# Graph attention: three of four windows summed by load, add and return instead of by an accumulating DMA

### What does this kernel compute?

```python
def _L0_gnn_ref(h, src, dst, Wm1, bm1, Wm2, bm2, Wn, bn, num_steps):
    for _ in range(num_steps):                      # 3
        e = jnp.concatenate([h[src], h[dst]], axis=-1)
        e = jax.nn.relu(e @ Wm1 + bm1)
        e = e @ Wm2 + bm2
        m = jax.ops.segment_sum(e, dst, num_segments=n_nodes)
        h = jax.nn.relu(jnp.concatenate([h, m], axis=-1) @ Wn + bn)
    return h

def _L1_gnn_ref(x, edge_index, edge_attr, WQ, WK, WV, WE, ...):
    Q = (x @ WQ).reshape(N, H, dh)                  # 8 heads of 16
    K = (x @ WK).reshape(N, H, dh)
    V = (x @ WV).reshape(N, H, dh)
    Eh = (edge_attr @ WE).reshape(-1, H, dh)
    score = K[src] * Q[dst] * (1.0 / np.sqrt(dh)) * Eh
    s = jnp.exp(jnp.clip(jnp.sum(score, axis=-1), -5.0, 5.0))
    msg = V[src] * s[:, :, None]
    wV = jax.ops.segment_sum(msg, dst, num_segments=N)
    Z = jax.ops.segment_sum(s, dst, num_segments=N)
    h_attn = (wV / (Z[:, :, None] + ATTN_EPS)).reshape(N, D)
    h = batch_norm(x + h_attn, gamma1, beta1)
    ff = jax.nn.relu(h @ W1 + b1) @ W2 + b2
    return batch_norm(h + ff, gamma2, beta2)

x = _layernorm(x + _L0_gnn_ref(x, src, dst, ..., 3), axis=-1)
x = _layernorm(x + _L1_gnn_ref(x, edge_index, edge_attr_128, ...), axis=-1)
```

### What was edited?

In the attention stage, streams 0, 1 and 2 no longer go through accumulating DMAs: SyncE loads their bands of `attn_sums`, VectorE adds them one step later, and ScalarE returns the sums with plain DMAs two steps later. Stream 3 (three chunks) stays accumulated by GpSimd, and its target rows are no longer picked from a window but gathered by an indirect DMA and transposed. SyncE's order in a step becomes offsets, bands, windows, edges; it was windows, edges, offsets. Window base addresses are loaded without the runtime bounds check in all stages (setup clamps them at 0 as well as above), and every block is made with `no_gpsimd_drain=True`.

```diff
-ATTEND_PLAN = Plan(picked=(0, 1, 2, 3), returned_parts=())
+ATTEND_PLAN = Plan(picked=(0, 1, 2), returned_parts=(0, 2))
...
-        block = ctx.enter_context(nc.Block())
+        block = ctx.enter_context(nc.Block(no_gpsimd_drain=True))
...
-        g.bases[0:1, bass.ds((i + b * g.PAIRS) * TILES + first, n)], [eng.engine], min_val=0, max_val=g.N - WINDOW)
+        g.bases[0:1, bass.ds((i + b * g.PAIRS) * TILES + first, n)], [eng.engine], min_val=0, max_val=g.N - WINDOW,
+        skip_runtime_bounds_check_because="setup clamps every base to 0 .. N - WINDOW")
...
+            def ends_of(b, j):
+                source, target = end(b, j, 0), end(b, j, 1)
+                if j not in plan.fetched:
+                    return [source]
+                return [source, (fetched[b][:, plan.fetched.index(j), :], *target[1:])]
...
+            def windowed(sp):
+                def step(i, b, remain=2, with_bands=True):
+                    load_offsets(g, s, sp, 0, i, b, g.near_table, near_offsets, "target_rows_found")
+                    if with_bands:
+                        load_bands(g, s, sp, 0, *ahead(i, b, -4), g.attn_sums, band_of, plan)
                     load_windows(g, s, sp, 0, i, b, g.x1_table, windows, plan)
...
+                    load_edges(i, b, remain)
...
-                    mm = pe.transpose(ps_target[:, j * P:(j + 1) * P], gathered[b][1][:, j, :], g.ident[:, :])
+                    mm = pe.transpose(ps_target[:, j * P:(j + 1) * P], fetched[b][:, plan.fetched.index(j), :], g.ident[:, :])
...
+            def return_sums(i, b):
+                bases = load_bases(g, act, i, b, plan.returned)
+                act.wait_ge(s["bands_added"][b], i + 1)
+                gate(g, act)
+                for j in plan.returned:
+                    table, rows_in = window_result_of(b, j)
+                    act.dma_start(window_of(table, bases[j], b, j), rows_in).then_inc(s["scattered"][b][j], 16)
...
                     if remain > 1:
                         copy_edges(*ahead(i, b, 2))
+                    if not first:
+                        return_sums(i - 1, b)
                     if remain > 0:
                         weigh(*ahead(i, b, 1), 3)
...
+                def add_bands(i, b):
+                    dve.wait_ge(s["result_ready"][b], i + 1)
+                    dve.wait_ge(s["bands_loaded"][b], (i + 1) * 16 * len(plan.returned))
+                    first, cols = round_at(b, first_returned), sum(SPANS[b][j] for j in plan.returned)
+                    sums = window_sums[b][:, first:first + cols, :].rearrange("p c f -> p (c f)")
+                    dve.tensor_tensor(sums, sums, bands[b][:, 0:cols, :].rearrange("p c f -> p (c f)"),
+                                      ALU.add).then_inc(s["bands_added"][b], 1)
...
                         weigh_values(*ahead(i, b, 1))
+                    if not first:
+                        add_bands(*ahead(i, b, -1))
                     if remain > 1:
                         copy_picked(*ahead(i, b, 2))
```

More of the change, by code:

```diff
@@ L459, in _ @@
             dve.wait_ge(ends_converted, 1)
-            dve.tensor_scalar(base_rows[0:G, :], edge_rows_f[0:G, 1, 0:GROUP:P], float(g.N - WINDOW), None,
-                              ALU.min).then_inc(bases_ready, 1)
+            dve.tensor_scalar(base_rows[0:G, :], edge_rows_f[0:G, 1, 0:GROUP:P], float(g.N - WINDOW), 0.0,
+                              ALU.min, ALU.max).then_inc(bases_ready, 1)
             dve.wait_ge(bases_ready, 1)
@@ L869, in gather_and_add_windows, with load_bands @@
         wait_for_scatters(s, pool, b, n_pairs + runs)
-def load_bands(g, s, sp, runs, i, b, table, bands, plan):
+def load_bands(g, s, sp, runs, i, b, table, band_of, plan):
     bases = load_bases(g, sp, i, b, plan.returned)
@@ L878, in load_bands @@
         gate(g, sp)
-        sp.dma_start(bands[b][:, chunks_in_sums(b, j), :].rearrange("p c f -> p (c f)"), window_of(table, bases[j], b, j)
-                     ).then_inc(s["bands_loaded"][b], 16)
+        sp.dma_start(band_of(b, j), window_of(table, bases[j], b, j)).then_inc(s["bands_loaded"][b], 16)
 def return_bands(g, s, act, runs, i, b, bases, window, plan):
@@ L1011, in pass_messages, with band_of @@
         bands = [sb(f"bands{b}", [P, plan.band_chunks, D]) for b in range(2)]
+        def band_of(b, j):
+            return bands[b][:, chunks_in_sums(b, j), :].rearrange("p c f -> p (c f)")
         def window_result_of(b, j):
             return g.sums[k % 2], window_sums[b][:, chunks_in_sums(b, j), :].rearrange("p c f -> p (c f)")
-        block = ctx.enter_context(nc.Block())
+        block = ctx.enter_context(nc.Block(no_gpsimd_drain=True))
         @block.gpsimd
@@ L1052, in step @@
                     if with_bands:
-                        load_bands(g, s, sp, runs, *ahead(i, b, -2), g.sums[k % 2], bands, plan)
+                        load_bands(g, s, sp, runs, *ahead(i, b, -2), g.sums[k % 2], band_of, plan)
                     load_offsets(g, s, sp, runs, i, b, g.near_table, near_offsets, "target_rows_found")
@@ L1062, in windowed @@
                 for b in range(2):
-                    load_bands(g, s, sp, runs, PAIRS - 1, b, g.sums[k % 2], bands, plan)
+                    load_bands(g, s, sp, runs, PAIRS - 1, b, g.sums[k % 2], band_of, plan)
             in_its_form(g, sp, general, windowed)
@@ L1566, in attend @@
         near_offsets = [sb(f"near_offsets{b}", [P, GROUP], I16) for b in range(2)]
-        windows = [sb(f"windows{b}", [P, CHUNKS, D]) for b in range(2)]
-        target_row = [sb(f"target_row{b}", [P, CHUNKS, P]) for b in range(2)]
+        windows = [sb(f"windows{b}", [P, max(plan.pick_chunks, TILES), D]) for b in range(2)]
+        target_row = [sb(f"target_row{b}", [P, max(plan.pick_chunks, TILES), P]) for b in range(2)]
+        fetched = [sb(f"fetched{b}", [P, len(plan.fetched), D]) if plan.fetched else None for b in range(2)]
         spread = [sb(f"spread{b}", [P, CHUNKS, P]) for b in range(2)]
@@ L1576, in attend, with chunks_in_round, round_at @@
         rounds = ((3,), (0, 1), (2,))
-        round_at = (0, 3, 6)
+        first_returned = min(r for r, streams in enumerate(rounds) if streams[0] in plan.returned)
+        def chunks_in_round(b, r):
+            return sum(SPANS[b][j] for j in rounds[r])
+        def round_at(b, r):
+            return sum(chunks_in_round(b, q) for q in range(r))
         def place_of(b, j):
@@ L1583, in place_of, with sums_at, band_of, window_result_of @@
             return r, at
+        def sums_at(b, j):
+            r, at = place_of(b, j)
+            return round_at(b, r) + at
+        bands = [sb(f"bands{b}", [P, CHUNKS - round_at(b, first_returned), AT]) for b in range(2)]
+        def band_of(b, j):
+            at = sums_at(b, j) - round_at(b, first_returned)
+            return bands[b][:, at:at + SPANS[b][j], :].rearrange("p c f -> p (c f)")
+        def window_result_of(b, j):
+            at = sums_at(b, j)
+            return g.attn_sums, window_sums[b][:, at:at + SPANS[b][j], :].rearrange("p c f -> p (c f)")
         ps_turn = ps("ps_turn")
@@ L1610, in _ @@
                 lambda eng: gather_and_add_windows(
-                    g, s, eng, 0, lambda b, j: [end(b, j, e) for e in range(1 + (j in plan.fetched))],
-                    window_result_of, PAIRS, plan))
+                    g, s, eng, 0, ends_of, window_result_of, PAIRS, plan))
         @block.sync
@@ L1632, in load_edges @@
                                  ).then_inc(s["edges_loaded"][b], 16)
-            def load(i, b, windowed, remain=2):
-                if windowed:
-                    load_windows(g, s, sp, 0, i, b, g.x1_table, windows, plan)
[L1637 to L1646, removed]
-                for remain in (1, 0):
-                    load(PAIRS - 1 - remain, 0, windowed, remain)
-                    load(PAIRS - 1 - remain, 1, windowed, remain)
-            in_its_form(g, sp, lambda _: over_pairs(False), lambda _: over_pairs(True))
+            def general(sp):
+                def step(i, b, remain=2):
+                    load_edges(i, b, remain)
+                    load_offsets(g, s, sp, 0, i, b, g.offset_table, offsets, "same_ready")
+                for i in loop(sp, 0, PAIRS - 2):
+                    step(i, 0)
+                    step(i, 1)
+                for remain in (1, 0):
+                    step(PAIRS - 1 - remain, 0, remain)
+                    step(PAIRS - 1 - remain, 1, remain)
@@ new lines, in windowed @@
+            def windowed(sp):
[3 more added lines that the diff above has]
+                        load_bands(g, s, sp, 0, *ahead(i, b, -4), g.attn_sums, band_of, plan)
+                    load_windows(g, s, sp, 0, i, b, g.x1_table, windows, plan)
+                    load_edges(i, b, remain)
+                for i in range(2):
+                    step(i, 0, with_bands=False)
+                    step(i, 1, with_bands=False)
+                for i in loop(sp, 2, PAIRS - 2):
+                    step(i, 0)
```

(33 more changed lines are left out.)

### What did one profiled run look like?

How to read it: one execution, slowest core, us unless ns; L and a number is a source line. 1 busy time by engine, 2 the same in 40 slices (tenths; PEclk the granted TensorE clock), 3 DMA queues, 4 the chain that set the end, 5 groups by cost and what they waited for, 6 DMA issues and landing times. The chain is left out here.

```text
span 4950.7 us, 113756 instructions
## 1 busy us (share of the span) xinstructions
PE 4201.5 (85%) x26286; PEld 3305.9 (67%) x26286; DVE 3016.6 (61%) x8045; ACT 1462.6 (30%) x3054; POOL 2666.7 (54%) x2995
## 2 busy tenths in 40 slices
PE   7799999987999999879999993049999996589943
PEld 6677777776777777767777772048888886544433
DVE  3366666633666666336666666866666665855587
ACT  2211111122111111221111114744444443333366
POOL 1377777713777777127777771148888885000034
PEclk9899999999999999999999996579999999989955
DMA  7688888777777777777777775879999997720367
GB/s 257 234 241 240 241 241 240 240 253 245 209 205 207 206 206 206 234 257 201 206 205 207 207 206 187 287 198 188 185 183 186 187 185 149 249 85 0 114 214 277
DMA packets 826420, 1023.56 MB, mean 207 GB/s; under 512 B 117191, under 2 KB 696838, under 8 KB 826342
## 3 DMA queue, kind: packets, MB, share of 16 engines
q1 hardware_dynamic: 474470, 512.91, 34.4%
q0 software_dynamic: 165040, 336.74, 27.6%
q10 hardware_dynamic: 186832, 173.00, 10.5%
HBM read 654.02 MB, written 368.18 MB: 206 GB/s over the span
## 5 line engine op out<-in xcount | busy, mean ns | idle before, releaser
L768 POOL DMA_INDIRECT gathered_m<-sums,numbers_m x1176 | 1125.7, 957 | 466.5 <-issue 368.4
L1203 ACT ACTIVATE hidden_m<-ps_hidden_m,bm_col 128x512 f32<-128x512 f32 x294 | 202.1, 687 | 1793.8 <-PE ps_hidden_m L1087 1793.8
L768 POOL DMA_INDIRECT gathered_m<-in_x_dram,numbers_m x588 | 563.2, 958 | 239.4 <-issue 190.3
L1097 PE MATMUL ps_msg_m<-Wm2n_sb,hidden_m 128*128 128x128 f32 x4704 | 573.4, 275 | 0.2 <-issue 0.2
L1083 PE MATMUL ps_hidden_m<-turned_m,Wm_sb 128*128 128x512 f32 x1176 | 556.8, 596 | 0.0
L1087 PE MATMUL ps_hidden_m<-turned_m,Wm_sb 128*128 128x512 f32 x1176 | 552.8, 592 | 0.0
L1097 PEld LDWEIGHTS ps_msg_m<-Wm2n_sb,hidden_m 128*128 128x128 f32 x4704 | 548.9, 192 | 0.4 <-issue 0.4
L1159 PE MATMUL ps_sum_m<-messages_m,spread_m 128*128 128x128 f32 x4410 | 540.8, 275 | 2.3 <-DVE messages_m L1287 2.3
L1297 DVE TENSOR_TENSOR window_sums_m<-ps_sum_m,bands_m 128x256 f32<-128x256 f32 (+1 forms) x882 | 405.8, 488 | 191.6 <-PE ps_sum_m L1159 175.7
L1159 PEld LDWEIGHTS ps_sum_m<-messages_m,spread_m 128*128 128x128 f32 x4410 | 515.8, 192 | 4.4 <-DVE messages_m L1287 2.9
L768 POOL DMA_INDIRECT gathered_t<-x_table,numbers_t x392 | 391.9, 1000 | 136.1 <-issue 119.5
(11 more groups left out here) (189 smaller groups left out, 7438.5 us busy)
## 6 DMA issues: line engine op xcount, KB each, us to landing
bands_m<-sums SPq DMA_DIRECT2D x441, 128.0 KB
bands_m<-sums SPq DMA_DIRECT2D x294, 192.0 KB
sums<-window_sums_m ACTq DMA_DIRECT2D x294, 192.0 KB
sums<-window_sums_m ACTq DMA_DIRECT2D x441, 128.0 KB
sums_in_u<-sums SPq DMA_DIRECT2D x98, 512.0 KB
sums<-new_sums_u POOLq DMA_DIRECT2D x98, 512.0 KB, 4.6
near_offsets_m<-near_table SPq DMA_DIRECT2D x294, 128.0 KB
bands_m<-sums SPq DMA_DIRECT2D x441, 64.0 KB
```

Of the source, the lines that this page charges most:

```text
L768: pool.indirect_dma_start(out=into, out_offset=None, in_=table, in_offset=bass.IndirectOffsetOnAxis(ap=index, axis=0)).then_inc(s["gathere ...
L1097: mm = pe.matmul(ps_msg[:, j * D:(j + 1) * D], hidden[m][:, j * P:(j + 1) * P], g.Wm2n_sb[:, m, :], start=(m == 0), stop=(m == 1))
L1203: act.activation(hidden[0][:, :], ps_hidden[0][:, :], ACT.Relu, bias=g.bm1_col[:, 0:1]).then_inc(s["hidden_ready"][0], 1)
```

### How fast was the old version?

| what | value |
|---|---|
| median of 3 runs | 4934.69 us |
| the profiled execution | 4952.55 us, span 4950.7 us |
| granted TensorE clock, mean | 0.932 |
| TensorE matmul busy | 4201.5 us (85%) |
| VectorE busy | 3016.6 us (61%) |
| GpSimd busy | 2666.7 us (54%) |
| ScalarE busy | 1462.6 us (30%) |
| DMA | 1023.56 MB, mean 207 GB/s |

### What happened to the run time?

The edit cost 1.9% of the run time.

The changed kernel takes 5035.76 us (median of 4 runs, 5014.96 to 5041.04) against 4935.07 us before: the ratio is 1.0194 (95% interval 1.017 to 1.0219), 101 us slower. The profiled execution took 5014.96 us with a span of 5013.4 us and is the fastest of the four; the other three lie at 5032.8 to 5041.0 us. The profiled execution of the kernel before (4952.55 us) was 17 us above the median of its timed runs. So the two traces lie closer together than the two medians.

A forecast was written before the change was run, and what follows sets the result against it. It took GpSimd to bound the attention stage at 9.0 us a group, TensorE close behind. 98 groups times 1.05 us saved give 103 us, plus 3 us for drains and unchecked addresses: 4829 us, range 4790 to 4885 us.

The forecast's parts named there:

- What bound the attention before (GpSimd): Attention stage: GpSimd's four gathers (5.2 us) and four additions (3.8 us) fill the 9.0 us group; TensorE follows at 8.27 us.
- What each engine would have to do: Attention, per group after the change: GpSimd 7.5 to 8.0 us, TensorE 7.7, DMA about 7.3, VectorE's addition about 0.8.
- the two are nearly level, so I expect 7.9 to 8.0 us a group: Attention: GpSimd at 7.5 to 8.0 us and TensorE at 7.7 us set the group's time after the change.
- The slower case that it named: Attention: SyncE's window and edge loads queue behind band loads awaiting returns; group 9.6 us, about 4995 us; chance of slower 0.04.
- The drains: Missing drains and unchecked addresses act where GpSimd waits for stores or TensorE is busy throughout; together 3 us gained.
- The gain itself: Attention stage: 98 groups, each 1.05 us shorter, gain 103 us.

### Why was the prediction wrong?

The prediction was 4829 us (4790 to 4885), faster, from 98 groups of the attention stage that were to shrink from 9.0 to 7.95 us each. Measured were 5035.8 us against 4935.1 us before, 101 us slower.

- **What bound the attention before (GpSimd): right, as far as the trace shows.** GpSimd filled the 9.0 us group with gathers and additions and waited for hardly anything. With the drains gone and the addresses unchecked, but all additions left on GpSimd, the attention took 906 us instead of 910, so those parts of the change hardly touch it. No run took work from GpSimd and changed nothing else.
- **What each engine would have to do: right.** GpSimd's five gathers and one addition take 7.8 us (four gathers of 0.98 us and one of 1.35, an addition of 0.99 us, 0.3 us of issue at each gather; forecast 7.5 to 8.0). TensorE is busy 7.6 us a group in the faster variant below, in which nothing holds it long (79.3 us of 90, at 8.65 us a group; forecast 7.7). VectorE's addition takes 0.72 or 0.86 us (forecast 0.8). DMA was busy 71% of 10.03 us, 7.1 us a group (forecast 7.3), no bound.
- **The step that failed: "the two are nearly level, so I expect 7.9 to 8.0 us a group".** With GpSimd at up to 8.0 us and TensorE at 7.7, it took the larger engine load for the time of a group and did not follow the reuse of `window_sums`, the buffer that ScalarE copies the sums into. The wait for that buffer is the main cause of the loss. Before, GpSimd issued the four additions within 8 us of the copy (copied at 3667.2 us, issued from 3671.2 to 3674.9), 8.4 us before ScalarE refilled the same buffer (3683.3). After the change the sums lie in that buffer until ScalarE returns them two groups later, in the same step in which ScalarE refills it. The refilling copy then waits until the returns have landed, 2.3 to 2.6 us behind the last issue, 1.35 to 1.6 us of it exposed. The copy gates TensorE's third sum, which gates the next group's projections and turned edges, whose results ScalarE copies before it issues the next returns: one closed chain of 10.03 us per group, each link waiting for the one before. With the sums kept instead in the buffer that the bands (the old rows of the table) are loaded into, so that the copy waits for no return and all else stays, the kernel took 4872.3 us, ratio 0.9848 instead of 1.0194. With the returns issued earlier, at the head of ScalarE's step, it took 4892.9 us; with the returns issued later, directly ahead of the copy, 5284.4 us. The time follows that wait, both ways.
- **The slower case that it named: the wrong queue.** It feared landings that add up behind SyncE's band loads, at 9.6 us a group and 4995 us, and gave a slower kernel a chance of 0.04. The landing was the right thing to fear, but it stretched ScalarE's chain: VectorE never waited for a band in the stretch read (0.0 us idle before its addition), and taking away ScalarE's wait alone, SyncE's order untouched, undid the loss. With the sum in the band buffer and the returns moved to SyncE as well, SyncE does become slow: 5023.7 us, with VectorE waiting 54 us in 180 for bands. But there too it waits for landings only 6.2 us in 180; the rest of its time goes into issues and the fetching of addresses.
- **The drains: mis-sized.** The prediction gave missing drains (GpSimd's drain at the end of a block) and unchecked addresses 3 us together. Without the drains alone the kernel before took 4901.8 us against 4943.3, 41 us; with unchecked addresses too 4902.6 us. The reasoning looked at busy stages, but at the one end of a block that was read, the gap between the last return of one stage and the first load of the next was 9.1 us with the drain and 5.5 us without; the 41 us are 3.2 us for each of the 13 blocks. So the attention's part alone costs about 141 us, of which the drains gave 41 back.
- **The gain itself: over-sized even without the wait.** With the wait gone a group takes 8.65 us, not 7.95, and the attention 866 us against 906 with all additions on GpSimd: a gain of 40 us where 103 were forecast. The trace of that kernel shows ScalarE without work for 2.1 us ahead of the weights, while it fetches window base addresses and issues three returns, and TensorE's third sum still 0.9 to 1.2 us behind the copy that follows. The prediction counted no time for issuing on ScalarE. That this is the remaining 0.7 us is argued from the trace and not shown: moving the issues to SyncE brought other waits, and with the issues at the head of ScalarE's step, in its wait for the projection, the key and value copy started 1.2 us late instead (8.88 us a group).

### What carries over to other kernels?

When a result is handed on later than before, ask what its buffer blocks in the meantime: a transfer out of a buffer must be issued at least its landing time (here 2.3 to 2.6 us behind the last issue) ahead of the instruction that refills it, and not by the same engine a few instructions earlier. Writing the sum into the operand whose buffer is free longer cost VectorE nothing here (0.79 us an addition either way) and removed the wait. Before the largest engine load is taken for the period, walk once around the chain of one group, with waits for buffers and the issuing time of DMAs in it; and count drains by the block, not by the busy stage.

### What did the runs show of the hardware?

- A block that ends with GpSimd's drain cost 3.2 us more than one without, on average over 13 blocks (41 us).
- Three plain DMAs with their addresses from registers cost ScalarE mostly 1.9 to 2.1 us between two instructions (1.3 to 1.5 us of it the issues themselves), as much as two of its largest copies (1.01 us for 128x1024).
- TensorE's clock made the long wait dearer. With the returns issued directly ahead of the copy, TensorE idled about 4 us in each group, and the granted clock was 0.83 to 0.91, a mix of the 1.2 and 2.4 GHz levels, where it was 1.00 with the sum kept in the band buffer; the eight key and value matmuls behind a wait took 2.84 us instead of 1.89. In the change itself the clock was 0.92 to 1.00. The Trainium skill (TensorE: Matmul & The Clock Gate, "What's actually happening") says that the throttled state is the default and activity releases it. The traces agree with that: the kernel with the longest waits of TensorE had the lowest clock.
- Accumulating took more DMA time for fewer bytes. With all windows accumulated the DMA engines were 92 to 94% busy at 185 GB/s, 8.4 us of a 9.0 us group for 1.67 MB. With 0.4 of the window rows accumulated, the rest loaded and returned, and one tile more gathered (the sum kept in the band buffer) they were 87% busy at 215 GB/s, 7.5 us of an 8.65 us group for 1.86 MB.
